# Turning half of each gathered expert tile with a DMA instead of TensorE

## The edit

The low half of each tile is turned by a transposing DMA, issued from SP's queue, from `got` to `heT`. TensorE turns 8 blocks per tile instead of 16, VectorE's copies of the low half are gone, and the product waits for the DMA. The DMA waits for the gathered rows and for the product that last read its half of `heT`; the next fetch into `got` waits for the DMA too. SP's loop of weight loads is divided: the last six loads are now issued one each ahead of a turning DMA.

```diff
-            with sp.Fori(2, N_UNITS) as u:
+            def unit(u):
                 sp.wait_ge(stage_in, 16 * u)
                 sp.sem_inc(passed, 1)
                 sp.wait_ge(w_lo, u - 1)
                 sp.sem_inc(passed, 1)
                 sp.dma_start(stage[:, u % 2, :], d["weights"][u]).then_inc(stage_in, 16)
+            def turn_low(i, b):
+                j = 2 * i + b
+                sp.wait_ge(got_ok[b], 16 * i + 16)
+                if later(i, b, 2):
+                    sp.sem_inc(passed, 1)
+                    sp.wait_ge(ex_ps, j - 1)
+                    sp.sem_inc(passed, 1)
+                sp.dma_start_transpose(heT[b][:, 1, :, :], got[:, b, HID:2 * HID]).then_inc(turned[b], 16)
+            with sp.Fori(2, U_LATE + 2) as u:
+                unit(u)
+            turn_low(0, 0)
+            sp.wait_ge(so_ps, T)
+            turn_low(0, 1)
+            for j in range(2, LATE):
+                unit(U_LATE + j)
+                turn_low(j // 2, j % 2)
+            with sp.Fori(LATE // 2, MAX_TILES // 2) as i:
+                turn_low(i, 0)
+                turn_low(i, 1)
+            turn_low(MAX_TILES // 2, 0)
...
             pool.wait_ge(tr_ps, 1)
+            pool.wait_ge(turned[0], 16)
             fetch(1, 0)
...
                         pool.wait_ge(tr_ps, 2 * i + b + 2)
+                        pool.sem_inc(passed, 1)
+                        pool.wait_ge(turned[1 - b], 16 * (i + b) + 16)
+                        pool.sem_inc(passed, 1)
                         fetch(i + 1 + b, 1 - b)
...
-            def turned_lo(i, b):
-                j = 2 * i + b
-                dve.wait_ge(tr_ps, j + 1)
-                if later(i, b, 2):
-                    dve.wait_ge(ex_ps, j - 1)
-                dve.tensor_copy(heT[b][:, 1, :, :], ps16[:, 5 + 2 * b, :].rearrange("p (h n) -> p h n", h=HB))\
-                   .then_inc(ht_lo, 1)
...
                     pe.wait_ge(ht_hi, j - 1)
-                    pe.wait_ge(ht_lo, j - 1)
-                for h in range(2):
-                    for k in range(HB):
-                        ins = pe.transpose(ps16[:, 4 + 2 * b + h, k * 128:(k + 1) * 128],
-                                           got[:, b, h * HID + k * 128:h * HID + (k + 1) * 128], ident[:, :])
+                for k in range(HB):
+                    ins = pe.transpose(ps16[:, 4 + 2 * b, k * 128:(k + 1) * 128],
+                                       got[:, b, k * 128:(k + 1) * 128], ident[:, :])
                 ins.then_inc(tr_ps, 1)
...
                 pe.wait_ge(ht_hi, j + 1)
-                pe.wait_ge(ht_lo, j + 1)
+                pe.wait_ge(turned[b], 16 * i + 16)
```

More of the change, by code:

```diff
@@ L268, in gps_layer @@
         so_ps, so_done = sem("so_ps"), sem("so_done")
-        pad_ok, idx_ok, got_ok, tr_ps, ht_hi, ht_lo, ex_ps, y_ok = (
-            sem("pad_ok"), sem("idx_ok"), [sem("got_ok0"), sem("got_ok1")], sem("tr_ps"),
-            sem("ht_hi"), sem("ht_lo"), sem("ex_ps"), sem("y_ok"))
+        pad_ok, idx_ok, got_ok, turned, tr_ps, ht_hi, ex_ps, y_ok = (
+            sem("pad_ok"), sem("idx_ok"), [sem("got_ok0"), sem("got_ok1")], [sem("turned0"), sem("turned1")],
+            sem("tr_ps"), sem("ht_hi"), sem("ex_ps"), sem("y_ok"))
         passed = sem("passed")
@@ L1281, in sout, with late @@
                                              in1=x_sb[:, t, :], op0=ALU.mult, op1=ALU.add).then_inc(so_done, 1)
-            def turned_lo(i, b):
-                j = 2 * i + b
-                dve.wait_ge(tr_ps, j + 1)
-                if later(i, b, 2):
-                    dve.wait_ge(ex_ps, j - 1)
-                dve.tensor_copy(heT[b][:, 1, :, :], ps16[:, 5 + 2 * b, :].rearrange("p (h n) -> p h n", h=HB))\
-                   .then_inc(ht_lo, 1)
             sout(0)
-            turned_lo(0, 0)
             with dve.Fori(1, T // 2) as i:
                 sout(i)
-            def routed(i, units):
+            def late(i):
                 for b in range(2):
[L1298 to L1301, removed]
+                    split_lo(2 * i + (U_LATE + b), 2 * i + (SLOT_LATE + b), (U_LATE + b) % 2)
+            late(0)
             with dve.Fori(1, LATE // 2) as i:
-                routed(i, True)
-            with dve.Fori(LATE // 2, MAX_TILES // 2) as i:
-                routed(i, False)
+                late(i)
         @block.tensor
```

## What the kernel has to compute

```python
h_shared = _swiglu(flat @ shared_in_w.T)
out_shared = h_shared @ shared_out_w.T + shared_out_b
g_idx = jnp.argmax(g_logits, axis=-1)                  # group of 4 experts
topv, topi = jax.lax.top_k(e_probs, K)                 # K = 2
topv = topv / (topv.sum(-1, keepdims=True) + 1e-08)
disp = g_idx[:, None] * EG + topi
h_expert = _swiglu(flat @ expert_in_w.T)               # (1250, 1024)
comb = jnp.zeros((S, E), flat.dtype).at[rows, disp].add(topv)
cnt = jnp.zeros((S, E), flat.dtype).at[rows, disp].add(1.0)
routed = cnt @ expert_out_bias
for e in range(E):
    routed = routed + comb[:, e:e + 1] * (h_expert @ expert_out_weight[e].T)
return (out_shared + routed).reshape(Bx, Tx, Cx)
```

## Baseline

| | before |
|---|---|
| median of 3 runs | 727.27 us (724.92 to 731.13) |
| profiled execution: its time | 728.44 us |
| profiled execution: its span | 726.7 us |
| PE busy | 678.9 us, 93% |
| DVE, ACT, POOL busy | 309.6, 296.6, 181.5 us |
| turned tiles, DVE copies `heT<-ps` | 27, 689 ns each |
| turned tiles, ACT copies `heT<-ps` | 27, 1022 ns each |

### Its profile

The page is one execution under the profiler, slowest core; times in us unless marked ns, Lnnn a source line. Parts: engine busy times, 40 slices in busy tenths (PEclk is TensorE's granted clock), DMA queues, the critical chain, the costliest instruction groups (busy, mean ns, idle before and its releaser), DMA issues.

```text
span 726.7 us, 12184 instructions
## 1 busy us (share of the span) xinstructions
PE 678.9 (93%) x3930; PEld 410.8 (57%) x3931; DVE 309.6 (43%) x695; ACT 296.6 (41%) x433; POOL 181.5 (25%) x206
## 2 busy tenths in 40 slices
PE   0599999999999999999999899999999899999993
PEld 0377667676555666666654445556555445555551
DVE  6798657547555553442306774212113432111110
ACT  4376655431366664544615423430005433222220
POOL 2010000027600111111221222232004656444441
PEclk9989999999999999999999999999999999999998
DMA  9211000002544123100110513105114987566653
GB/s 243 89 59 60 1 1 1 1 16 68 171 145 140 59 86 102 42 28 32 54 57 0 173 60 116 59 29 175 55 42 128 261 257 140 128 130 129 130 101 41
DMA packets 17742, 65.57 MB, mean 90 GB/s; under 512 B 2345, under 2 KB 2685, under 8 KB 13737
## 3 DMA queue, kind: packets, MB, share of 16 engines
q1 hardware_dynamic: 6911, 35.38, 14.8%
q0 software_dynamic: 7776, 21.24, 13.8%
q10 hardware_dynamic: 3018, 8.46, 3.6%
HBM read 49.79 MB, written 15.28 MB: 90 GB/s over the span
## 4 chain that ended last, share of the span: by engine, by line
PE 65%; issue 16%; DVE 7%; DMA 5%; POOL 3%; ACT 2%; DVEq 0%; SPq 0%; POOLq 0%; ACTq 0%
PE ps L1318 48%; PE ps L1459 6%; PE ps L1403 4%; PE ps L1603 3%; POOL he L388 2%; DMA got<-hid,gcur 2%; PE ps L1343 1%; DVE wslots L780 1%; DMA stage<-weights 1%; PE ps L1442 1%; ACT wslots L466 1%; DMA hid<-he 1%; PE ps L1619 1%; DVE st L817 1%; POOL out L433 1%
## 5 line engine op out<-in xcount | busy, mean ns | idle before, releaser
L1318 PE MATMUL ps<-wslots,heT 128*128 x648 | 145.5, 382 | 1.7 <-issue 1.1
L1318 PE MATMUL ps<-fT,wslots 128*128 128x417 f16 (+1 forms) x576 | 105.0, 343 | 5.5 <-DVE h_s L1238 5.5
L1318 PE MATMUL ps<-wslots,fT 128*125 128x512 f16 x480 | 107.1, 380 | 0.3
L1318 PEld LDWEIGHTS ps<-wslots,heT 128*128 128x128 f16 x648 | 63.3, 98 | 73.5 <-issue 4.7
L780 DVE SCALAR_TENSOR_TENSOR wslots<-stage,wslots 128x2048 f16<-128x2048 f32 (+1 forms) x31 | 72.0, 2334 | 54.4 <-ACT wslots L466 54.2
L1318 PEld LDWEIGHTS ps<-fT,wslots 128*128 128x128 f16 x576 | 56.0, 98 | 53.3 <-DVE h_s L1238 7.6
L1318 PEld LDWEIGHTS ps<-wslots,fT 128*125 128x125 f16 (+1 forms) x480 | 64.4, 136 | 35.6 <-DVE fT L1078 0.5
L1318 PE MATMUL ps<-wslots,xnT 128*125 128x512 f16 x240 | 59.6, 401 | 13.0 <-DVE wslots L780 11.9
L466 ACT ACTIVATE wslots<-stage 128x2048 f16<-128x2048 f32 (+1 forms) x31 | 58.6, 1904 | 21.2 <-DMA stage<-weights 18.7
L433 POOL DMA_INDIRECT out<-y,scur x27 | 47.4, 1756 | 61.5 <-ACT y L750 36.5
L388 POOL TENSOR_TENSOR he<-h,he 125x512 f16<-125x512 f32 x20 | 23.1, 1155 | 158.2 <-ACT he L644 158.2
(11 more groups left out here) (235 smaller groups left out, 868.7 us busy)
## 6 DMA issues: line engine op xcount, KB each, us to landing
stage<-weights SPq DMA_DIRECT2D x31, 1024.0 KB, 5.0
hid<-he ACTq DMA_DIRECT2D x10, 500.0 KB
out<-acc ACTq DMA_DIRECT2D x10, 250.0 KB
x_sb<-x SPq DMA_DIRECT2D x2, 896.0 KB
out<-pad ACTq DMA_DIRECT2D x2, 256.0 KB, 2.2
x_sb<-x SPq DMA_DIRECT2D x1, 448.0 KB
got<-hid,gcur POOLq DMA_INDIRECT x27, 4.9
out<-y,scur POOLq DMA_INDIRECT x27, 4.9
```

Of the source, the lines that this page charges most:

```text
L1318: ins = pe.matmul(out_ap, left(lh, k), right(rh, k), start=start and k + lh + rh == 0, stop=stop and k == blocks - 1 and lh == 1)
```

## Measured

Slower: a run takes 3.2% more time than it did.

The changed kernel is slower: 753.38 us as the median of 4 runs, beside 729.03 us as the median of 4 runs of the kernel before. The ratio is 1.0324, with a 95% interval of 1.0245 to 1.0402, or about 24 us. One of the four executions of the changed kernel (762.81 us) showed a slower state of the chip: it counts in the median, where the other three alone have 751.82 us, and is left out of the ratio.

A forecast was written before the change was run, and what follows sets the result against it. TensorE paced the tile stage before; afterwards the buffer's DMA round trip would, at (6.5 + 7) / 2 = 6.75 us a tile, adding 18 us over 27 tiles. Forecast 745 us, with 8 chances in 10 for 712 to 800 us.

The forecast's parts named there:

- a round trip of DMAs: Tile stage, two buffers: a buffer is gathered, turned by DMA and gathered again within two tiles; 6.75 us a tile.
- TensorE's saving: Tile stage: 8 of 16 turns leave TensorE's path, about 0.53 us a tile; 27 tiles could save 14 us.
- The turn: Transposing DMA of 256 KB in each tile, estimated at 7 us on engines already more than half busy.
- The sum: Tile stage: (6.5 + 7) / 2 = 6.75 us a tile, 0.67 more than now; 27 tiles add 18 us.
- The first eight tiles: There the turn also stands behind a 1 MB load on the same queue; called worst, no size given.

## Looking back

### Why the prediction was right, and where it was off

The prediction said 745 us, slower, within 712 to 800 us, because of a round trip of DMAs; the kernel took 753.38 us against 729.03 us.

**The main cause was named.** With two buffers, rows are gathered and turned by a DMA, and only then can the buffer be filled again. The main cause of the loss is that the fetch of the next rows waits for the turning DMA. With the turn reading a block of weights that never changes and that wait left out, all bytes, packets and the product's own wait kept, the kernel took 728.98 us, against 729.44 us for the kernel before that ran beside it. With the same source and the wait put back alone it took 753.11 us. That is 24.1 us, as much as the whole loss. In the changed kernel itself, over tiles 8 to 25, GpSimd stood ten times before a turn that had not landed, for 20.1 us in all. Without the wait the rest of the change about cancels: tiles 0 to 8 took 64.1 us, where the kernel before takes 56.7 us, and tiles 8 to 25 took 96.4 us in place of 104.3 us. The DMA engines' load is not the limit by itself: without the wait they were 0.99 busy over tiles 8 to 25.

**TensorE's saving was sized nearly rightly.** The prediction had a tile save 0.53 us of its 6.08 us by half the turns. With the wait gone, a tile takes 5.67 us, and in the changed kernel itself tiles that wait for nothing come 5.62 us apart, 0.46 us less than before.

**The turn was mis-sized.** The sum took half of a fetch (6.5 us) and a turn (7 us, an estimate) as the time of a tile, and so 18 us more over 27 tiles. The median turn landed in 4.8 us. By the same formula such a turn gives 5.65 us a tile: it would have hidden, and the sum would have said faster. So the forecast of a slower kernel, by its own sum, hung on a turn that was sized too long. In fact tiles 8 to 25 took 6.42 us each, 0.28 us more than before, or 4.8 us in all. The step that failed is that a single landing stood for all of them. A turn took 3.0 us at best; a turn and a gather issued both at 676.9 us took 8.6 and 8.5 us, although they are on different queues, and GpSimd then waited 5.24 us for that turn. With the wait, a late landing delays the next fetch, GpSimd's next operation behind it, and the turn after that. Without it, the longest recorded landing of tiles 8 to 25 was 5.5 us for a gather and 5.7 us for a turn (half of them are recorded), and TensorE waited for none. That the late ones are passed on in this way is read from the timeline; what the runs show is the price of the wait. A shorter DMA in the same place costs less: with a plain DMA of the same 256 KB and all waits kept, median landing 2.6 us, the kernel took 734.02 us. The Trainium skill, "DMA: Bandwidth & Descriptors", section "Issuing engines are not separate DMA queues", says that DMAs of ScalarE, SyncE and GpSimd run on the same 16 engines in the end and interleave; this trace agrees in that transfers from SyncE's and GpSimd's queues were late together, with those 8.6 and 8.5 us.

**The first eight tiles were called the worst, and not priced.** They cost 17.7 of the 26.5 us between the two profiled executions. The prediction had the turn stand behind a 1 MB load in the queue. What mattered as much was that SP, in program order, couldn't issue the turn before the load, and the load waits for the staging buffer: the turn of tile 2 went out 12.2 us behind the start of tile 0's product. With the turn ahead of the load it went out 5.5 us behind it, tiles 0 to 8 took 61.2 us instead of 74.4 us, and the kernel 741.88 us. With the loads cut to 64 KB tiles 0 to 8 took 58.3 us, and those of the kernel before, cut in the same way, 53.0 us in place of 56.7 us. The two experiments overlap and are not to be added.

**Two costs were not in the sum.** The product of tile 0 starts 4.06 us later. Of these, 0.85 us are there ahead of any turn: the first gather is issued at 489.53 us and not at 488.68 us. The first turn and a 1 MB load are issued at about 494 us, just as an output row's store goes out, and the chain of waits has that store for 10.04 us. VectorE waits 10.2 us for it, and 8.6 us for the same store in the kernel before; TensorE idles 1.97 us behind it, and its next 24 matmuls take 7.01 us instead of 5.32 us, at a mean granted clock of 0.76. That the first turn is what slowed the store was not tried by itself. The second cost is the clock in the tile stage: after 7.31 us of idling at tile 2 the granted clock was 0.50 (1.2 GHz), and the 24 matmuls took 8.29 us in place of 5.34 us. The mean granted clock of tiles 0 to 8 fell from 0.97 to 0.86.

So the mechanism was right, and the total, 8.4 us off, was luck: a turn that was sized too long for the later tiles stood in for a price that was missing in the first ones and for late landings.

**What stays open.** Whether the turns would do better on another engine's queue was not measured, nor was a third buffer for the gathered rows, which should loosen the round trip without changing the data. Among the four kernels that keep both the turning form and the wait, tiles 8 to 25 took 109.1 to 114.4 us; each is one profiled execution, and what sets how often transfers are late in each was not settled. Whether the scattering DMA that is under way beside a late pair is part of the cause was not tried either.

### What to carry to other kernels

Before a step of a double-buffered loop is moved to a DMA, write down the whole round trip of the buffer, and ask which engine's next issue now waits for that landing: the median landing alone doesn't give the price, as here one of 4.8 us should have hidden by the sum, and the wait cost 24.1 us. A new DMA on a queue that also carries loads takes over their waits by program order, so put it ahead of them, or look what they wait for. An idle TensorE can pay twice, once for the gap and once for the clock after it: 7.31 us of idling were followed by 24 matmuls in 8.29 us in place of 5.34 us.

### What the runs showed of the hardware

- A transposing DMA of 256 KB between two places of SBUF is 1056 packets and, by estimate from the page's shares, 1.85 us of all 16 engines, and lands in 3.0 us at best; a plain one is 144 packets, 0.76 us and 2.2 us. Its issue holds SP's queue for 1.23 us instead of 0.46 us. The Trainium skill, "Advanced Engine Details and Errata", section "X-Bar Transpose (TRN2)", has transposing DMAs as fast as regular ones; at this size they are not, by a factor of 1.4 in the shortest landing and 2.4 in engine time, and the measurement decides.
- A DMA share of 0.99 over 96 us went with a TensorE that was busy for all but 0.5 us of them. The share says how long packets are under way, and not that the engines can take no more: 185 GB/s were moved there, and 337 GB/s in a stretch of the changed kernel with the same share, with a 1 MB load under way:

```profile
572.50:577.10 4.60, 4.60 (x16) 1.67 (x14) 0.00 (x0) 0.00 (x0) 2.91 (x5) 0.75 0.99 337
```
